# Expert tiles turned by transposing transfers instead of TensorE

**Trace summary.** The page is one execution under the profiler, slowest core; times in us unless marked ns, Lnnn a source line. Parts: engine busy times, 40 slices in busy tenths (PEclk is TensorE's granted clock), DMA queues, the critical chain, the costliest instruction groups (busy, mean ns, idle before and its releaser), DMA issues. The chain is left out here.

```text
span 2162.4 us, 35897 instructions
## 1 busy us (share of the span) xinstructions
PE 1870.4 (86%) x9588; PEld 1324.7 (61%) x9589; DVE 1362.2 (63%) x3020; ACT 761.3 (35%) x1527; POOL 825.9 (38%) x823
## 2 busy tenths in 40 slices
PE   3589999999999999989999988637999999999990
PEld 2367766766666756667766756525666666666660
DVE  3778887877887877878877874213444444444445
ACT  3334434434434434434434432212222222232323
POOL 2123333332242332243332230124555555555554
PEclk7799999999999999999999998869999999999995
DMA  8223123123133223133123120068333333333337
GB/s 282 61 78 105 52 86 102 53 83 102 43 94 102 58 78 102 41 94 103 50 87 102 46 78 24 15 213 254 59 58 63 59 59 59 59 59 60 59 53 238
DMA packets 155390, 187.60 MB, mean 87 GB/s; under 512 B 38672, under 2 KB 134224, under 8 KB 154960
## 3 DMA queue, kind: packets, MB, share of 16 engines
q1 hardware_dynamic: 110288, 115.44, 17.1%
q0 software_dynamic: 40704, 67.40, 15.4%
q10 hardware_dynamic: 4352, 4.20, 0.6%
HBM read 119.23 MB, written 67.73 MB: 86 GB/s over the span
## 5 line engine op out<-in xcount | busy, mean ns | idle before, releaser
L1619 PE MATMUL pu<-w_ug,xh 128*128 x1728 | 361.7, 358 | 20.6 <-issue 11.8
L1758 POOL DMA_INDIRECT sums_dram<-yo,meta_in x144 | 227.2, 1578 | 255.8 <-DVE yo L1728 245.0
L1712 DVE TENSOR_TENSOR gate_hid<-pu,gate_hid 128x448 f32<-128x448 f32 x144 | 89.9, 625 | 361.3 <-ACT gate_hid L1680 361.3
L1619 PEld LDWEIGHTS pu<-w_ug,xh 128*128 128x128 bf16 x1728 | 169.2, 99 | 169.8 <-issue 46.1
L1680 ACT ACTIVATE gate_hid<-pu 128x448 f32<-128x448 f32 x144 | 78.4, 545 | 455.8 <-PE pu L1619 437.9
L793 PE MATMUL pb<-x1T,w_sw 128*128 128x256 f32 x1024 | 231.8, 383 | 0.7 <-ACT x1T L911 0.7
L793 PEld LDWEIGHTS pb<-x1T,w_sw 128*128 128x128 f32 x1024 | 193.7, 191 | 47.3 <-issue 15.5
L1645 PE MATMUL py<-w_dn,hh 112*128 x1728 | 215.4, 275 | 1.1 <-DVE yo L1728 1.1
L1645 PEld LDWEIGHTS py<-w_dn,hh 112*128 112x128 bf16 x1728 | 168.5, 98 | 22.1 <-issue 1.8
L1748 POOL DMA_INDIRECT xin<-x_dram,meta_in x144 | 142.2, 987 | 71.5 <-issue 42.9
L609 PE MATMUL pa<-w_in,xT 128*128 128x512 f32 (+1 forms) x384 | 155.7, 551 | 14.6 <-DMA xT<-in_xT 13.9
(11 more groups left out here) (246 smaller groups left out, 3458.7 us busy)
## 6 DMA issues: line engine op xcount, KB each, us to landing
w_stage<-in_w_ug SPq DMA_DIRECT2D x64, 224.0 KB
split_ug<-w_parts SPq DMA_DIRECT2D x64, 224.0 KB
w_ug<-split_ug SPq DMA_DIRECT2D x16, 896.0 KB, 13.5
xg_dram<-xg SPq DMA_DIRECT2D x16, 512.0 KB, 3.5
rows<-sums_dram SPq DMA_DIRECT2D x32, 256.0 KB, 5.5
w_stage<-in_w_dn SPq DMA_DIRECT2D x32, 224.0 KB
split_dn<-w_parts SPq DMA_DIRECT2D x32, 224.0 KB
w_dn<-split_dn SPq DMA_DIRECT2D x16, 448.0 KB, 14.5
```

Source lines behind the costliest of these rows:

```text
L1619: last = mm(pu[:, 2 * b + w, 0:EH], xh[:, b, xp, c, :], w_ug[:, bass.ds(e, 1), wp, c, w * EH:(w + 1) * EH], start=n == 0, stop=n == 3 * DC ...
L1758: nc.gpsimd.indirect_dma_start(out=sums_dram[m % 2], out_offset=bass.IndirectOffsetOnAxis(ap=meta[:, m, 0:1], axis=0), in_=yo[:, m % 2, :] ...
```

**Starting point.**

- median of 3 runs: 2149.7 us (2145.91 to 2153.9)
- profiled execution, its span: 2164.68 us, 2162.4 us
- PE busy: 1870.4 us, 86% of the span
- DVE busy: 1362.2 us, 63%
- POOL (GpSimd) busy: 825.9 us, 38%
- ACT (ScalarE) busy: 761.3 us, 35%
- mean DMA rate: 87 GB/s

**Reference program.**

```python
logits = xf @ gate_inp.T
topv, topi = jax.lax.top_k(logits, K)                 # K = 4 of E = 16
w = jax.nn.softmax(topv.astype(jnp.float32), axis=-1).astype(x.dtype)
dense_w = jnp.zeros((n, E), x.dtype).at[jnp.arange(n)[:, None], topi].set(w)
u = jnp.einsum('nc,ehc->neh', xf, W_up)               # C = 256, H = 448
g = jnp.einsum('nc,ehc->neh', xf, W_gate)
h = jax.nn.silu(g) * u
y = jnp.einsum('neh,ech,ne->nc', h, W_down, dense_w)
```

**Modification.** x is stored in HBM as two bf16 halves side by side, split once per sequence by GpSimd. In the expert stage SyncE (SP) turns the gathered halves of x, and the split halves of the hidden product, by transposing transfers from SBUF to SBUF. TensorE's turns, with their PSUM tiles and the splits out of them, are gone. ScalarE and VectorE split the hidden product in SBUF, padded from 112 to 128 columns per chunk. The loads of slots move from SP to ScalarE's queue. The gate product comes before the up product, the down product three tiles behind instead of two; there are two PSUM tiles for it and four output tiles instead of two. The loop is unrolled 16 times, not 8. The weights' loads are spread over four semaphores, each load waiting for the one four before.

```diff
-UN = 8
+UN = 16
+XS = 4
+WS = 4
...
+            def c7(s):
+
+                pool.wait_ge(x3_ready.sem, x3_ready.at(s))
...
+                nc.gpsimd.tensor_copy(x3_parts[:, :, 0, :], x3[:, :, :]).then_inc(x3_split.sem, 1)
+                pool.wait_ge(x3_split.sem, x3_split.at(s, 1))
+                carrier.take()
+                nc.gpsimd.tensor_tensor(x3_parts[:, :, 1, :], x3[:, :, :], x3_parts[:, :, 0, :], ALU.subtract
+                                        ).then_inc(x3_split.sem, 1)
...
-        xin = sb("xin", [P, XS, D])
-        xh = sb("xh", [P, 2, 2, DC, P], BF16)
...
+        xin = sb("xin", [P, XS, 2 * D], BF16)
+        xh = sb("xh", [P, XS, 2 * DC, P], BF16)
+        gate = sb("gate", [P, EH])
+        hid = sb("hid", [P, EH])
+        hs = sb("hs", [P, 2, 2, EJ, P], BF16)
+        hh = sb("hh", [P, XS, 2 * EJ, P], BF16)
+        yo = sb("yo", [P, XS, D])
...
+            def turn_x(r, m):
+                i, b = UN * r + m, m % XS
+                if later(i, XS):
+                    sp.wait_ge(ug_done.sem, ug_done.at(i - XS))
                     carrier.take()
+                sp.wait_ge(x_in[b].sem, x_in[b].at(turn(r, m)))
+                carrier.take()
+                sp.dma_start_transpose(xh[:, b, :, :], xin[:, b, :]).then_inc(x_turned[b].sem, 16)
+
+            def turn_h(r, m):
+                i, b = UN * r + m, m % XS
                 if later(i, XS):
...
+                    sp.wait_ge(down_done.sem, down_done.at(i - XS))
+                    carrier.take()
+                sp.wait_ge(h_split.sem, h_split.at(i))
+                carrier.take()
+                sp.dma_start_transpose(hh[:, b, :, :], hs[:, m % 2, :, :, :].rearrange("p h j l -> p (h j l)")
+                                       ).then_inc(h_turned[b].sem, 16)
...
             def step(r, m):
-                parts(r, m, 4, run=load_meta)
+                parts(r, m, 2, run=turn_x)
+                parts(r, m, 0, run=turn_h)
                 if isinstance(r, int) and 3 <= UN * r + m + 4 < NE:
                     load_weights(UN * r + m + 4)
...
                 parts(r, m, 0, run=up_gate)
-                parts(r, m, -1, run=transpose_h)
-                parts(r, m, 2, run=transpose_x)
-                parts(r, m, -2, run=down)
-
-            steps(pe, step, -2, ntile + 2)
+                parts(r, m, -3, run=down)
+
+            steps(pe, step, 0, ntile + 3)
...
             def step(r, m):
-                parts(r, m, -3, run=scatter)
-                parts(r, m, 3, run=gather)
...
+                parts(r, m, -4, run=scatter)
+                parts(r, m, 4, run=gather)
```

More of the change, by code:

```diff
@@ L231, in build @@
     meta_dram = nc.dram_tensor("meta_dram", [nslot, 4], U32).ap()
-    x3_dram = nc.dram_tensor("x3_dram", [ntok, D], F32).ap()
+    x3_dram = nc.dram_tensor("x3_dram", [ntok, 2 * D], BF16).ap()
     sums_dram = [nc.dram_tensor(f"sums_dram{n}", [ntok + P, D], F32).ap() for n in range(2)]
@@ L367, in layers_block @@
         x3T = sb("x3T", [P, DC, T])
+        x3_parts = sb("x3_parts", [P, NT, 2, D], BF16)
         logits = sb("logits", [P, NT, NE])
@@ L497, in layers_block @@
         x3_ready = sig("x3_ready", NT)
+        x3_split = sig("x3_split", 2)
         x3_transposed = sig("x3_transposed", 1)
@@ L554, in store_x3, with store_parts @@
                 sp.wait_ge(x3_ready.sem, x3_ready.at(s))
-                for to, rows in ((x3_dram, x3), (sums_dram[0], x3)):
-                    sp.dma_start(to[bass.ds(s * T, T), :].rearrange("(t p) d -> p t d", p=P), rows[:, :, :]
-                                 ).then_inc(x3_stored.sem, 16)
+                sp.dma_start(sums_dram[0][bass.ds(s * T, T), :].rearrange("(t p) d -> p t d", p=P), x3[:, :, :]
+                             ).then_inc(x3_stored.sem, 16)
                 sp.dma_start(sums_dram[1][bass.ds(s * T, T), :].rearrange("(t p) d -> p t d", p=P),
                              nothing[:, :].rearrange("p (t d) -> p t d", d=D)).then_inc(x3_stored.sem, 16)
+            def store_parts(s):
+                sp.wait_ge(x3_split.sem, x3_split.at(s))
+                sp.dma_start(x3_dram[bass.ds(s * T, T), :].rearrange("(t p) d -> p t d", p=P),
+                             x3_parts[:, :, :, :].rearrange("p t h d -> p t (h d)")).then_inc(x3_stored.sem, 16)
             def load_piece(e, k):
@@ L594, in store_xg @@
                 sp.dma_start(xg_dram.rearrange("(t p) d -> p t d", p=P), xg[:, :, :]).then_inc(xg_stored.sem, 16)
-            run_skewed(sp, ORDER["SP"], nseq, {"A2": store_xg, "N0": load_x, "A0": load_rows, "C7": store_x3, "WL": store_piece})
+            run_skewed(sp, ORDER["SP"], nseq, {"A2": store_xg, "N0": load_x, "A0": load_rows, "C7": store_x3, "C9": store_parts, "WL": store_piece})
             for n in range(2):
@@ L1076, in b6 @@
                 pb_.end()
+            def c7(s):
+                pool.wait_ge(x3_ready.sem, x3_ready.at(s))
+                if later(s):
+                    pool.wait_ge(x3_stored.sem, x3_stored.before(s))
+                carrier.take()
[4 more added lines that the diff above has]
+                                        ).then_inc(x3_split.sem, 1)
             def d8(s):
@@ L1090, in _ @@
             run_skewed(pool, ORDER["POOL"], nseq, {"G1": g1, "A2": a2, "AX": select, "A2L": a2_late, "A5": a5, "A6": a6, "B2": b2, "B3": b3,
-                                                   "B6": b6, "D8": d8})
+                                                   "B6": b6, "C7": c7, "D8": d8})
             pool.wait_ge(meta_stored.sem, meta_stored.at(nseq - 1))
@@ L1475, in experts_block @@
 def experts_block(nc, ntok, cap, ntile, ident, waited, small, base, table, meta_dram, x3_dram, sums_dram, split_ug, split_dn):
-    XS = UN // 2
     with ExitStack() as ctx:
@@ L1488, in experts_block @@
         meta = sb("meta_in", [P, UN, 4], U32)
-        xin = sb("xin", [P, XS, D])
-        xh = sb("xh", [P, 2, 2, DC, P], BF16)
[L1491 to L1495, removed]
-        pu = ctx.enter_context(nc.psum_tensor("pu", [P, 4, 512], F32))
[L1498 to L1505, removed]
+        xin = sb("xin", [P, XS, 2 * D], BF16)
[5 more added lines that the diff above has]
+        yo = sb("yo", [P, XS, D])
+        pu = ctx.enter_context(nc.psum_tensor("pu", [P, 4, 512], F32))
+        py = ctx.enter_context(nc.psum_tensor("py", [P, 2, 512], F32))
+        weights_in = [sig(f"weights_in{n}", 32) for n in range(WS)]
         meta_in = [sig(f"meta_in{n}", 16) for n in range(XS)]
         x_in = [sig(f"x_in{n}", 16) for n in range(XS)]
[L1508 to L1511, removed]
+        x_turned = [sig(f"x_turned{n}", 16) for n in range(XS)]
+        ug_done = sig("ug_done", 2)
         gate_ready = sig("gate_ready", 1)
         hid_ready = sig("hid_ready", 1)
-        h_transposed = sig("h_transposed", 1)
+        rest_cleared = sig("rest_cleared", 1)
         h_high = sig("h_high", 1)
         h_split = sig("h_split", 1)
+        h_turned = [sig(f"h_turned{n}", 16) for n in range(XS)]
         down_done = sig("down_done", 1)
@@ L1519, in experts_block, with turn, pair @@
         y_stored = [sig(f"y_stored{n}", 16) for n in range(2)]
+        def turn(r, m):
+            return UN // XS * r + m // XS
+        def pair(r, m):
+            return UN // 2 * r + m // 2
         def steps(eng, run, first, last):
@@ L1548, in _, with load_weights @@
             carrier = Carrier(sp, waited)
[L1550 to L1553, removed]
-                    carrier.take()
+            def load_weights(e):
+                if e >= WS:
+                    sp.wait_ge(weights_in[e % WS].sem, weights_in[e % WS].at(e // WS - 1))
+                sp.dma_start(w_ug[:, e, :, :, :].rearrange("p h c n -> p (h c n)"),
+                             split_ug[e].rearrange("p h c n -> p (h c n)")).then_inc(weights_in[e % WS].sem, 16)
+                sp.dma_start(w_dn[:, e, :, :, :].rearrange("p h j d -> p (h j d)"),
+                             split_dn[e].rearrange("p h j d -> p (h j d)")).then_inc(weights_in[e % WS].sem, 16)
@@ L1555, in load_meta @@
+            def turn_x(r, m):
+                i, b = UN * r + m, m % XS
+                if later(i, XS):
+                    sp.wait_ge(ug_done.sem, ug_done.at(i - XS))
+                    carrier.take()
+                sp.wait_ge(x_in[b].sem, x_in[b].at(turn(r, m)))
[3 more added lines that the diff above has]
+                i, b = UN * r + m, m % XS
                 if later(i, XS):
-                    sp.wait_ge(meta_in[m % XS].sem, meta_in[m % XS].at(2 * r + m // XS - 1))
+                    sp.wait_ge(down_done.sem, down_done.at(i - XS))
+                    carrier.take()
+                sp.wait_ge(h_split.sem, h_split.at(i))
@@ L1557, in load_meta @@
                 carrier.take()
[L1558 to L1565, removed]
@@ L1567, in _ @@
-            for i in range(3):
-                load_meta(0, i)
+                sp.dma_start_transpose(hh[:, b, :, :], hs[:, m % 2, :, :, :].rearrange("p h j l -> p (h j l)")
```

(112 more changed lines are left out.)

**Effect.** New time over old: 0.9645, so faster.

The kernel takes 2073.0 us (median of 4 runs, 2070.92 to 2074.54) where the kernel before takes 2148.22 us on the same chip: 75.2 us less, a ratio of 0.9645 with a 95% interval of 0.9624 to 0.9667. The profiled execution took 2073.37 us.

The account below looks back on a forecast made before the run. The prediction took TensorE to bound the expert stage: 2150 - 110 (128 tiles) + 35 (15 for queue waits, 20 for the first 16 tiles) = 2075 us, range 2030 to 2290.

Parts of the forecast that it names:

- The main cause: Expert stage: TensorE sets the pace, busy 384.12 of 400 us; the change takes 0.66 us of turns per tile off it.
- The gain per tile: Expert stage: a tile falls from 4.44 to 3.58 us, 0.86 us less; over 128 tiles 110 us.
- the small gaps around it: Expert stage, TensorE: gaps around the 0.66 us of turns, counted with them in the 0.86 us saved per tile.
- The waits that the transfers give back: Expert stage: DMA load of 2.95 us per tile stays narrowly under 3.58; 15 us lost to waits between queues.
- The cost of the start: First 16 expert tiles: 6.3 MB of transposes compete with weight loads for a nearly full DMA, costing 20 us.
- 110 - 15 - 20: Whole kernel: 110 us gained over 128 tiles, less 15 for queue waits and 20 for the first 16 tiles.
- GpSimd's new splits: Two new GpSimd passes per sequence, in a stage where it is a third busy: given no cost.
- The way to the other side: Expert stage: transposes at a quarter of plain rate, 7.0 us DMA per tile, 330 us lost, about 2480 us; no separate chance.

**Why the prediction came out, and which of its terms were off.**

**The main cause held: TensorE's turns set the gain.** The prediction took TensorE as the bound of the expert stage and the six fp32 turns per tile, 0.66 us, as what the change takes off it. The kernel went from 2148.2 to 2073.0 us. With turns of the same size put back on TensorE, and everything else as changed, it takes 2141.5 us: 68.5 of the 75.2 us return, and the undisturbed tile goes from 3.58 back to 4.23 us. The second gain is the longer loop: unrolling the kernel before 16 times, and nothing else, gives 16.6 us. The two are more than the whole. If they add, all else that changed costs 68.5 + 16.6 - 75.2 = 10 us.

**The gain per tile was set too high.** The prediction subtracted 3.58 us from the mean tile, 4.44 us, and booked the whole 0.86 to the turns, "the small gaps around it" included. The gaps of 0.2 us are no gaps around the turns. The tile of before takes 4.24 us, and one tile in eight 5.9, where the loop starts again. The change goes round its loop every 16 tiles and so loses half of the restarts. The mean of the later tiles, those behind the first 16, fell from 4.46 to 3.77 us, by 0.69; over 127 tiles that is 87.7 us, where the prediction had 110 less 15. By the runs with one part alone, 0.10 of the 0.69 is the unrolling (4.46 to 4.36), 0.53 the turns (4.30 to 3.77), and 0.06 the rest.

**The waits that the transfers give back were the right size, but not for the reason given.** The prediction took 15 us back for queues in each other's way. With plain copies in place of the transposes the later tiles run at 3.63 instead of 3.77 us, 18 us in all. The estimate behind it was off: it took the transposes at the rate of plain loads, 1.36 us of all 16 engines per tile, and with 1.59 us for gathers and scatters came to a DMA load of 2.95 us in a tile of 3.58. They took 2.01 us, with gathers and scatters at 1.80 beside them, 3.81 us in a tile of 3.70 (packets overlap). A plain copy of the same bytes took 1.06 us. That 15 came so near to 18 is therefore in part luck, and whether the DMA engines or SP's longer issues (1.23 us for a transpose, 0.47 for a plain copy) hold TensorE up stays open: of TensorE's 8.0 us of waits between 1600 and 1900 us the trace puts only 0.4 down to a turned tile. The Trainium skill, on its page "DMA: Bandwidth & Descriptors", section "Latency and other measured facts", gives transposing transfers 261 GB/s in one measured kernel with a non-contiguous middle dimension, and about 350 to 400 GB/s in the contiguous case. By the lower figure, as an estimate, the 393 KB of a tile would be 1.5 us. The trace agrees with neither: 393 KB / 2.01 us, beside other traffic, are 195 GB/s.

**The cost of the start was set too high.** The prediction gave 20 us to the first 16 tiles, whose transposes compete with the weight loads. From the last routing matmul to the 17th gate evaluation the trace has 132.7 us after and 128.2 before, so the start lost 4.5 us. The first gate evaluation comes 5.1 us later (33.5 and 28.5 us behind that matmul), and from there to the 17th it is 99.2 us after and 99.8 before. The transposes do cost there: with plain copies it is 87.7 us. Two things are known to give something back: with the turns put back on TensorE the same stretch takes 102.8 us, 3.6 more, and the unrolling alone, which also frees the weight loads from waiting for the first stored results, took 2.8 us off it in the kernel before. What gave back the rest stays open.

**So the sum is better than its terms.** 110 - 15 - 20 came to 75 us, and 75.2 were measured, but too much gain per tile and too much loss at the start offset each other; that the number was met so closely is luck. In the traces the later tiles give 87.7 us, the start takes back 4.5 and the time behind the last gate evaluation 1.7, which leaves 81.5. The remaining 6 us down to the measured 75.2 are not located: the profiled run of before was 16 us above its median, and the first stage ended 9 us earlier in the trace after than in that of before. That stage ended between 1391 and 1408 us in the traces of the six kernels, in no order of the kernels, so GpSimd's new splits, 0.63 and 1.39 us per sequence, seen in time that it was idle, cost nothing that shows.

**The way to the other side did not come, but was near.** It needed transposes at a quarter of the plain rate, which would have given about 2480 us, more than the top of the prediction's own range (2290). They ran at about half (1.06 against 2.01 us), and the DMA share rose from 0.37 to 1.05. One more plain copy of 262 KB per tile, issued by SP, is enough to lose the whole gain: 2153.5 us, with TensorE busy 90% and a part of its waits for turned tiles.

**What to carry to other kernels.**

Work that leaves a full engine is worth its time there only as long as the way it goes instead has room: here 0.66 us a tile left TensorE, 0.53 were kept, and the transfers, at a DMA share of 0.37 before and 1.05 afterwards, had no room for one more copy of 262 KB per tile. Before a mean time per tile is compared with a sum of durations, look at single periods; a mean of 4.44 was 4.24 in most tiles and 5.9 in every eighth, and the difference belonged to the loop. A test of the pace is cheap: add the removed work back on constants, and add a transfer of known size, and see which of the two the time follows. An added transfer also lengthens the queue that issues it and holds its buffers, so it tests the whole way of the transfers and not the DMA engines alone.

**What was not expected of the hardware.**

A transposing transfer between SBUF tiles held the 16 engines 1.9 times as long as a plain copy of the same bytes (2.01 and 1.06 us for 393 KB, each beside the kernel's other traffic). With the turns put back on TensorE, where the same transfers had a longer tile, it was 0.423 x 300 / 70 = 1.81 us. The transposing transfers moved in packets of 246 bytes on average (31.61 MB in 128544), the plain copies in packets of 1369 (32.52 MB in 23760). SP's issue of a transpose took 1.2 us, the same for 512 columns as for 1024, but up to 4.98 us while weights were being loaded. Timelines of SP in the kernel after, in the later tiles and then among the first 16:

```profile
1799.20 1.23 SPq L1595 DMA_TRANSPOSE hh<-hs  x1
1800.72 1.23 SPq L1586 DMA_TRANSPOSE xh<-xin  x1
```

```profile
1477.63 4.98 SPq L1595 DMA_TRANSPOSE hh<-hs  x1
1482.65 0.58 SPq L1574 DMA_DIRECT2D w_ug<-split_ug  x1
```

A DMA share above 1 is no proof of a stop: at 1.05 TensorE was still busy 97%. It is a warning all the same, for at 1.10 it was busy 90%.
